# Attention kernel on eight cores: second-pass scores and exponentials in half steps of one bank

## The chip, the cores and the metric

One Trainium2 chip, eight cores, one launch. Each core works alone on one batch and one quarter of its 1024 tokens. The metric is the device time of the slowest core in microseconds. Before the change it is 341.91 us, the median of three runs (341.56 to 342.31).

## The reference, cut to what matters

Four blocks are added to x in turn: a cross attention without heads, a small expert block, a cross attention with 16 heads, and a feed-forward block. The change touches only the third one:

```python
x = x + _L1_xattn_ref(_layernorm(x), ctx_1024, ctx_1024, mask, Wq, bq, Wk, bk, Wv, bv, Wo, bo)
# inside, heads of depth 32, 2048 keys:
logits = einsum('bhqd,bhkd->bhqk', q, k) / sqrt(32) + mask * -1e9
attn = softmax(logits, axis=-1)
out = einsum('bhqk,bhkd->bhqd', attn, v)
```

## The kernel before, in words

A core has 256 queries and 2048 keys. The 16 heads are taken in four quads of four. Softmax needs the greatest logit of each query row, so the kernel goes over the scores twice.

The **first pass** makes scores with queries on the partitions, one tile of 128 queries by 512 keys (one PSUM bank) with one matmul (line 1102), and VectorE reduces the tile to its row maximum (`part_max`, line 1238). A quad has 32 such tiles. From the maxima VectorE makes a row shift, TensorE turns it (line 1267), and VectorE writes it into `q_aug` (line 1193). Quads 1 to 3 are covered here, 96 tiles. Quad 0 was done earlier, in the stage before.

The **second pass** makes the scores again with keys on the partitions, and with mask and shift folded into the contraction. It has 64 steps, 16 to a quad, each for 128 keys. One step is four matmuls, one for each head of the quad, 114 rows by 256 queries (line 1296), into two PSUM banks. ScalarE turns both banks into `exps` with one instruction of 1024 columns (line 1159). Then TensorE multiplies them with the values (line 1308, sixteen matmuls of 32 columns in the record for two steps), and with a matrix of ones for the denominators (line 1315), after GpSimd (in the last quad VectorE) has added two steps into a `pair_sum` (line 1137, in the last quad lines 1199 and 1203).

The order on TensorE is written out by hand. Two steps are one **period** p, of 32: step 2p, the first-pass tiles of place 0, step 2p+1, the tiles of place 1, then the values and sums of period p-1 (a visit), then the tiles of place 2. `QUAD1_SLOTS` and `LATER_SLOTS` (lines 1003 and 1004) say how many tiles each period takes in the three places. The keys of `LATER_SLOTS` count from the first period of a quad, so that key -2 is period 6 for quad 2 and period 14 for quad 3. The tiles by period are 5 in periods 0 to 4, 4 in period 5, then 2, 3, 3, 4, 5, 5, 5, 5 in periods 6 to 13, the same again in periods 14 to 21, and none from 22 on. `LED = 3` tiles stand ahead of period 0. In period 7, 15 and 23 the turn of the next quad's shift stands at the head of place 0.

PSUM has eight banks. First-pass tiles go round three of them, `FIRST = (0, 1, 4)`: a tile waits until VectorE has read the tile three before it. The second-pass steps go round two pairs, `SECOND = (2, 5)`, banks 2 and 3 and banks 5 and 6: step g waits for the exponential of step g-2. Bank 7 takes the values and sums of a quad, bank 4 the sums of the last quad, when no first-pass tile is left. `exps` has four slots (`P_SLOTS`), so the exponential of step g also waits for the values of step g-4 and the pair sum that holds them.

At the second period of a quad (9, 17 and, for quad 2's heads, 25) VectorE also computes the reciprocals of the denominators of the quad before, in four pieces (`inverse`, line 1213) between its tiles. They wait for ScalarE's copy of bank 7 (line 1151).

The names that the change touches: `FIRST`, `SECOND`, `LED`, `LATER_SLOTS`, `second` in `tensor` (lines 1286 to 1298), the loop over g in `scalar` (lines 1153 to 1160), and every wait that counts `second_done` or `exp_done`.

Of the kernel before, what the change touches and what calls it, by code (L numbers as in the profile page):

```python
# [12 lines left out]
ACT = mybir.ActivationFunctionType  # L13
# [6 lines left out]
OWN = SQ // QUARTERS  # L20
# [5 lines left out]
KT = SK // P  # L26
# [6 lines left out]
HPQ = P // HD  # L33
# [112 lines left out]
STEPS = QUADS * KT  # L146
HEAD_SLOTS = 10
FIRST_TILES = HPQ * QT * NCH
NM = HPQ * QT
P_SLOTS = 4  # L150
# [7 lines left out]
def cols(c):  # L158
    return slice(c * P, (c + 1) * P)
# [125 lines left out]
def first_stage(nc, d, s, sh, m, sem):  # L285
# [528 lines left out]
    def tensor(pe):  # L814
# [65 lines left out]
        for step in ORDER:  # L880
# [104 lines left out]
            elif kind == "query1":  # L985
# [13 lines left out]
LAST_SUMS = [(j, j + 1) for j in range(PERIODS - QP, PERIODS, 2)]  # L999
LAST_PAIR = PERIODS - 1  # L1000
POOL_PAIRS = PERIODS - QP
LED = 3
QUAD1_SLOTS = {p: (2, 2, 1) for p in range(6)}
LATER_SLOTS = {-2: (0, 1, 1), -1: (1, 1, 1), 0: (1, 1, 1), 1: (1, 2, 1), 2: (2, 2, 1), 3: (2, 2, 1), 4: (2, 2, 1),
               5: (2, 2, 1)}
TURN_PERIOD = QP - 1

# [1 line left out]
def first_pass_order():  # L1009
# [5 lines left out]
    for u in range(1, QUADS):  # L1015
        start = (u - 1) * QP
        tiles = [("tile", u, h, t, n) for h in range(HPQ) for t in range(QT) for n in range(NCH)]
        slots = QUAD1_SLOTS if u == 1 else LATER_SLOTS
        places = [(start + p, place) for p, counts in slots.items() for place, n in enumerate(counts) for _ in range(n)]
        if u == 1:  # L1020
            before, tiles = tiles[:LED], tiles[LED:]
        assert len(places) >= len(tiles)
# [6 lines left out]
def second_stage(nc, d, s, sh, m, sem):  # L1029

    ps = sh.ps
    FIRST, SECOND, BOTH, LAST_SUM = (0, 1, 4), (2, 5), 7, 4
    k_aug, q_aug, v_sb, probs, pair_sum, o_all = m.k_aug, m.q_aug, m.v_sb, m.exps, m.pair_sum, m.o_all
    part_max, row_max, shift_hi, shift = m.part_max, m.row_max, m.shift_hi, m.shift
    ones, ident, inverse, both = m.ones, m.ident, m.inverse, m.bo0
# [4 lines left out]
    first_done, first_read = sem("first_done"), sem("first_read")  # L1040
    shift_step, shift_moved = sem("shift_step"), sem("shift_moved")
    second_done, exp_done, values_done = sem("second_done"), sem("exp_done"), sem("values_done")
# [8 lines left out]
    sh.first_count = len(first_order)  # L1051
    SHIFT_STEPS = 4

    def pair_ready(j):

        return (pair_added, j + 1) if j < POOL_PAIRS else (pair_by_dve, j - POOL_PAIRS + 1)
# [9 lines left out]
    def load_head(sp, head):  # L1066

        quad, rows, slot = head // HPQ, slice(head % HPQ * HD, (head % HPQ + 1) * HD), head % HEAD_SLOTS
        if head >= HEAD_SLOTS:
            sp.wait_ge(second_done, KT * ((head - HEAD_SLOTS) // HPQ + 1))  # L1070
        else:
            sp.dma_start(k_aug[slot][K_MASK:K_ROWS, :].bitcast(F32), s["mask"]).then_inc(head_loaded[slot], 16)
            sp.dma_start(k_aug[slot][K_SHIFT:K_MASK, :].rearrange("l (n q) -> l n q", n=NCH).bitcast(F32),
                         m.rows[HD:HD + SHIFT_ROWS, :].unsqueeze(1).to_broadcast([SHIFT_ROWS, NCH, 512])
                         ).then_inc(head_loaded[slot], 16)
        for i, half in enumerate((0, 1, 0)):
            sp.dma_start(k_aug[slot][i * HD:(i + 1) * HD, :].bitcast(F32), s["k"][half, quad, rows, :]
                         ).then_inc(head_loaded[slot], 16)
# [52 lines left out]
    def gpsimd(pool):  # L1131
        for j in range(POOL_PAIRS + SCALE_AT + 1):
            if j < POOL_PAIRS:
                pool.wait_ge(exp_done, 2 * j + 2)
                if j >= 2:
                    pool.wait_ge(*pair_used(j - 2))
                nc.gpsimd.tensor_tensor(pair_sum[j % 2][:, :, :], probs[2 * j % P_SLOTS][:, :, :],  # L1137
                                        probs[(2 * j + 1) % P_SLOTS][:, :, :], ALU.add).then_inc(pair_added, 1)
            if j % QP == SCALE_AT and j >= QP:
                u = j // QP - 1  # L1140
                pool.wait_ge(inverted, CHUNKS * (u + 1))
                pool.wait_ge(both_moved, u + 1)
                nc.gpsimd.tensor_tensor(o_all[:, u, :], both[:, 0:OWN], inverse[:, :], ALU.mult).then_inc(o_scaled, 1)

    def scalar(act):
        def move_both(u):
            act.wait_ge(values_done, (u + 1) * KT)
            act.wait_ge(sums_done, (u + 1) * QP)
            if u > 0:
                act.wait_ge(o_scaled, u)  # L1150
            nc.scalar.activation(both[:, :], ps[:, BOTH, :], ACT.Copy).then_inc(both_moved, 1)

        for g in range(STEPS):
            act.wait_ge(second_done, g + 1)
            if g >= P_SLOTS:
                act.wait_ge(values_done, g - P_SLOTS + 1)
                act.wait_ge(*pair_ready((g - P_SLOTS) // 2))
            at = SECOND[g % 2]
            nc.scalar.activation(probs[g % P_SLOTS][:, :, :].rearrange("p (a b) q -> p a (b q)", a=2),  # L1159
                                 ps[:, at:at + 2, :], ACT.Exp).then_inc(exp_done, 1)  # L1160
            if g % 2 == 1 and g >= KT:
                u, at = g // KT - 1, g % KT // 2
                if at == MOVE_AT:
                    move_both(u)
                elif at == BIAS_AT:
                    act.wait_ge(o_scaled, u + 1)
                    nc.scalar.activation(o_all[:, u, :], o_all[:, u, :], ACT.Identity, bias=m.bv1[:, u:u + 1]
                                         ).then_inc(o_biased, 1)

    def vector(dve):  # L1170
# [23 lines left out]

        def add_pairs(j):

            dve.wait_ge(exp_done, 2 * j + 2)
            dve.wait_ge(*pair_used(j - 2))
            v.tensor_tensor(pair_sum[j % 2][:, :, :], probs[2 * j % P_SLOTS][:, :, :],
                            probs[(2 * j + 1) % P_SLOTS][:, :, :], ALU.add).then_inc(pair_by_dve, 1)  # L1200
            if j % 2 == 1:
                dve.wait_ge(*pair_ready(j))
                v.tensor_tensor(pair_sum[j % 2][:, :, :], pair_sum[(j - 1) % 2][:, :, :], pair_sum[j % 2][:, :, :], ALU.add
                                ).then_inc(group_added, 1)
# [56 lines left out]
    def tensor(pe):  # L1261
        mm = nc.tensor.matmul
# [23 lines left out]
        def second(g):  # L1286
            u, kt = divmod(g, KT)
            if kt == 0 and u > 0:
                pe.wait_ge(first_read, first_at[("turn", u)] + 1)
            if g >= 2:  # L1290
                pe.wait_ge(exp_done, g - 1)
            else:
                pe.wait_ge(shift_moved, 1)
                pe.wait_ge(sh.act_done, ACT_AT[("v", NCH - 1, CT - 1)])
            for h in range(HPQ):
                last = mm(ps[:, SECOND[g % 2] + h // 2, h % 2 * OWN:(h % 2 + 1) * OWN],  # L1296
                          k_aug[(u * HPQ + h) % HEAD_SLOTS][:, cols(kt)], q_aug[u][:, h, :], start=True, stop=True)
            last.then_inc(second_done, 1)

        def values(g):  # L1300
            u, kt = divmod(g, KT)
            if kt == 0:
                pe.wait_ge(sh.act_done, ACT_AT[("v", NCH - 1, CT - 1)])
                if u > 0:
                    pe.wait_ge(both_moved, u)
            pe.wait_ge(exp_done, g + 1)
            for h in range(HPQ):
                last = mm(ps[h * HD:(h + 1) * HD, BOTH, 0:OWN], v_sb[kt // CT][:, kt % CT, (u * HPQ + h) * HD:(u * HPQ + h + 1) * HD],  # L1308
                          probs[g % P_SLOTS][:, h, :], start=(kt == 0), stop=(kt == KT - 1), skip_group_check=True)
            last.then_inc(values_done, 1)  # L1310
# [28 lines left out]
        def last_visit():  # L1339

            values(STEPS - 2)
            pe.wait_ge(*pair_ready(LAST_PAIR - 1))
            add_up(pair_sum[(LAST_PAIR - 1) % 2], LAST_SUM, 0, False, False)
            add_up(probs[(STEPS - 2) % P_SLOTS], LAST_SUM, 0, False, False)
            pe.wait_ge(exp_done, STEPS)
            add_up(probs[(STEPS - 1) % P_SLOTS], LAST_SUM, 0, False, True).then_inc(sums_done, 1)
            values(STEPS - 1)

# [22 lines left out]
def third_stage(nc, d, out, sh, m, sem):  # L1371

    ps = sh.ps
# [90 lines left out]
    def tensor(pe):  # L1464
        mm = nc.tensor.matmul
# [3 lines left out]
        for t in range(QT):  # L1469
            for k in range(QUADS):  # L1470
                if k == QUADS - 1:
                    pe.wait_ge(sh.last_step, 3 * t + 3)
                last = mm(ps[:, ROWS[t], :], o_all[:, k, cols(t)], m.w["wo1"][:, k, :], start=(k == 0),  # L1473
                          stop=(k == QUADS - 1))
            last.then_inc(proj_done, 1)

        def turn(t):
            pe.wait_ge(ln_done, t + 1)
            if t == 0:
                pe.wait_ge(sh.exp_done, STEPS)  # L1480
            else:
                pe.wait_ge(cols_ready[t - 1], 2)
            for c in range(CT):
                last = nc.tensor.transpose(ps[:, TURN[c // HALF], c % HALF * P:(c % HALF + 1) * P], xn[:, t, cols(c)],
                                           ident[:, :])
                if c % HALF == HALF - 1:
                    last.then_inc(turned, 1)
# [134 lines left out]
```

## Time and profile before

| | |
|---|---|
| median of three runs | 341.91 us |
| profiled execution, its own time | 342.0 us |
| its span, slowest core (core 1) | 340.2 us |
| spans of the other cores | 338.8 to 339.8 us |
| granted TensorE clock, every core | 1.000 |
| busy share PE, DVE, ACT, POOL | 96%, 65%, 44%, 34% |
| second stage, core 1 | 199.9 to 309.0 us |

All rows are of core 1. PE is TensorE's matmul, PEld its weight load, DVE is VectorE, ACT ScalarE, POOL GpSimd. A row of the timeline has the start, the time from the start of the first to the end of the last instruction merged in it, the engine, line, operation, names, shapes and count, and in brackets the idle time before it and what ended that. Matmuls overlap, so what one group costs TensorE is read from its start to the start of the next group. L with a number is a line of the kernel before.

### The profile page before, as it was taken

How to read it: one execution, taken by the hardware profiler on the slowest of the kernel's cores; microseconds unless marked ns; L12 is line 12 of the kernel's file. 1: busy time of each engine (PE TensorE's matmuls, PEld its weight loads, DVE VectorE, ACT ScalarE, POOL GpSimd, SP SyncE). 2: the span in 40 equal slices, each digit the busy share in tenths (PEclk: the TensorE clock that was granted, in tenths of full speed). 3: DMA queues.
4: the chain of work that ended last, by engine and by line, in shares of the span. 5: the costliest groups of instructions: out<-in, count | busy, mean ns of one | idle time of the engine just before them, and what ended most of it. 6: DMA issues, size and time to landing. Idle time of an engine off the chain costs nothing.

```text
span 340.2 us, 6286 instructions; the slowest of 8 cores (338.8 to 340.2 us)
## 1 busy us (share of the span) xinstructions
PE 325.6 (96%) x2373; PEld 256.0 (75%) x2373; DVE 221.3 (65%) x380; ACT 149.1 (44%) x234; POOL 115.2 (34%) x97
## 2 busy tenths in 40 slices
PE   1999999999999999999999999999999999999896
PEld 1798989898899987777888766667667666664795
DVE  5483855588737862644558898888877983885411
ACT  1373514304926451141311134566556555982463
POOL 5020301000760266560300007667657658200400
PEclk9999999999999999999999999999999999999999
DMA  6999999495999299850836119109505960000001
GB/s 171 312 313 297 107 218 346 106 212 143 122 251 220 101 189 215 201 106 0 176 94 144 54 52 191 31 18 228 131 0 142 308 204 0 2 2 0 4 15 49
DMA packets 24046, 46.56 MB, mean 137 GB/s; under 512 B 4778, under 2 KB 7850, under 8 KB 22332
## 3 DMA queue, kind: packets, MB, share of 16 engines
q1 hardware_dynamic: 23724, 46.14, 57.0%
q8 instruction: 20, 0.33, 0.4%
q14 instruction: 10, 0.08, 0.1%
q10 hardware_dynamic: 292, 0.01, 0.1%
HBM read 34.03 MB, written 8.93 MB: 126 GB/s over the span
## 4 chain that ended last, share of the span: by engine, by line
PE 88%; DVE 5%; POOL 2%; issue 1%; DMA 1%; ACT 1%; SPq 0%; DVEq 0%; POOLq 0%
PE ps L165 21%; PE ps L917 12%; PE ps L1102 9%; PE ps L1308 8%; PE ps L1296 8%; PE ps L877 7%; PE ps L951 7%; PE ps L1315 3%; DVE part_max L1238 3%; PE ps L894 3%; PE ps L1509 2%; PE ps L1503 2%; PE ps L1473 2%; PE ps L849 1%; DMA xs<-in_x 1%
## 5 line engine op out<-in xcount | busy, mean ns | idle before, releaser
L1159 ACT ACTIVATE exps<-ps 128x1024 f32<-128x1024 f32 x64 | 62.5, 1024 | 40.4 <-PE ps L1296 40.4
L1137 POOL TENSOR_TENSOR pair_sum<-exps,exps 128x1024 f32<-128x1024 f32 x24 | 57.3, 2386 | 65.3 <-ACT exps L1159 65.3
L1238 DVE TENSOR_REDUCE part_max<-ps 128x1 f32<-128x512 f32 x96 | 61.2, 680 | 12.6 <-PE ps L1102 12.2
L1102 PE MATMUL ps<-k_aug,q_aug 114*128 114x512 f32 x128 | 48.2, 430 | 1.8 <-DVE part_max L1238 0.9
L917 PE MATMUL ps<-w_kv,ctxT 128*128 128x512 f32 x192 | 48.5, 396 | 0.0
L165 PE MATMUL ps<-ctxT,w_kv 128*128 128x512 f32 x192 | 45.0, 391 | 0.0
L917 PEld LDWEIGHTS ps<-w_kv,ctxT 128*128 128x128 f32 x192 | 35.8, 188 | 8.5 <-issue 0.5
L1296 PEld LDWEIGHTS ps<-q_aug,k_aug 114*128 114x128 f32 x256 | 36.9, 188 | 6.8 <-issue 2.5
L165 PEld LDWEIGHTS ps<-ctxT,w_kv 128*128 128x128 f32 x192 | 35.6, 188 | 7.3
L1296 PE MATMUL ps<-q_aug,k_aug 114*128 114x256 f32 x256 | 40.2, 286 | 0.0
L1102 PEld LDWEIGHTS ps<-k_aug,q_aug 114*128 114x128 f32 x128 | 23.0, 188 | 16.0 <-DVE part_max L1238 12.2
L1308 PE MATMUL ps<-exps,v_sb 128*32 128x256 f32 x512 | 34.4, 385 | 0.0
L588 ACT ACTIVATE v_sb<-ps 128x512 f32<-128x512 f32 x16 | 9.5, 596 | 48.1 <-PE ps L917 48.1
L585 ACT ACTIVATE k_part<-ps,bk 128x512 fp32r<-128x512 f32 x16 | 10.9, 686 | 31.5 <-PE ps L165 28.7
L165 PEld LDWEIGHTS ps<-folded,ctxT 128*128 128x128 f32 x192 | 23.4, 189 | 0.2
L165 PE MATMUL ps<-folded,ctxT 128*128 128x258 f32 x192 | 23.5, 282 | 0.0
L785 DVE TENSOR_REDUCE early_max<-ps 128x1 f32<-128x1024 f32 x16 | 19.5, 1224 | 5.2 <-PE ps L1102 5.2
L1308 PEld LDWEIGHTS ps<-exps,v_sb 128*32 128x32 f32 x512 | 13.5, 109 | 12.4 <-issue 4.9
L737 DVE SCALAR_TENSOR_TENSOR k_part<-ps,bk,k_part 128x512 fp32r<-128x512 f32 x16 | 11.8, 739 | 16.9 <-ACT k_part L585 15.6
L951 PE MATMUL ps<-exps_high,ctx_high 128*128 128x258 f32 x64 | 18.3, 285 | 0.0
L951 PE MATMUL ps<-exps_high,ctx_low 128*128 128x258 f32 x64 | 18.1, 282 | 0.0
L951 PE MATMUL ps<-exps_low,ctx_high 128*128 128x258 f32 x64 | 18.0, 282 | 0.0
(199 smaller groups left out, 488.7 us busy)
## 6 DMA issues: line engine op xcount, KB each, us to landing
k_aug<-scratch_k SPq DMA_DIRECT2D x48, 256.0 KB
scratch_k<-k_part SPq DMA_DIRECT2D x32, 256.0 KB, 8.9
stage<-in_ctxT SPq DMA_DIRECT2D x4, 1024.0 KB, 16.9
stage<-in_ctx SPq DMA_DIRECT2D x4, 1024.0 KB, 9.3
q_aug<-q_part SPq DMA_DIRECT2D x48, 32.0 KB, 1.9
k_aug<-rows SPq DMA_DIRECT2D x10, 128.0 KB
w_q_v<-in_wq0T SPq DMA_DIRECT2D x4, 256.0 KB, 7.1
w_k<-in_wk SPq DMA_DIRECT2D x1, 1024.0 KB, 10.8
```

The lines of the kernel that those rows point to most:

```text
L165: last = nc.tensor.matmul(out, w, x, start=(k == 0), stop=(k == len(pairs) - 1))
L737: v.scalar_tensor_tensor(out=k_part[1][slot % K_SLOTS][:, :], in0=ps[:, bank(step), :], scalar=bk1[:, step[2]:step[2] + 1], in1=k_part[0][ ...
L785: v.tensor_reduce(m.early_max[:, i // 2, i % 2:i % 2 + 1], ps[:, at:at + 2, :].rearrange("p n k -> p (n k)"), AX_X, ALU.max).then_inc(dve_ ...
L877: last = mm(out, w, x, start=(k == 0), stop=(k == len(pairs) - 1))
L917: last = mm(out, w, x, start=(j == 0), stop=(j == len(pairs) - 1))
L951: last = mm(ps[:, c, 0:NT], rows[a][:, k, cols(c)], exps[b][:, k, :], start=(n + k + i == 0), stop=(n == NCH - 1 and k == CT - 1 and i == ...
L1102: return nc.tensor.matmul(out, q_aug[u][:, h, cols(t)], k_aug[(u * HPQ + h) % HEAD_SLOTS][:, n * 512:(n + 1) * 512], start=True, stop=True)
L1137: nc.gpsimd.tensor_tensor(pair_sum[j % 2][:, :, :], probs[2 * j % P_SLOTS][:, :, :], probs[(2 * j + 1) % P_SLOTS][:, :, :], ALU.add).then_ ...
L1159: nc.scalar.activation(probs[g % P_SLOTS][:, :, :].rearrange("p (a b) q -> p a (b q)", a=2), ps[:, at:at + 2, :], ACT.Exp).then_inc(exp_do ...
L1238: v.tensor_reduce(part_max[:, h * QT + t, n:n + 1], ps[:, bank, :], AX_X, ALU.max).then_inc(first_read, 1)
L1296: last = mm(ps[:, SECOND[g % 2] + h // 2, h % 2 * OWN:(h % 2 + 1) * OWN], k_aug[(u * HPQ + h) % HEAD_SLOTS][:, cols(kt)], q_aug[u][:, h, : ...
L1308: last = mm(ps[h * HD:(h + 1) * HD, BOTH, 0:OWN], v_sb[kt // CT][:, kt % CT, (u * HPQ + h) * HD:(u * HPQ + h + 1) * HD], probs[g % P_SLOTS ...
```

## The change

Scores and exponentials of the second pass go in half steps: two matmuls into one bank, then one exponential of 512 columns. The half steps go round three single banks, 2, 3 and 5, so a half step waits for the exponential of the half step three before it. The bank that this leaves over, 6, joins the first-pass ring, which has four banks now: 0, 1, 4, 6. In the last quad, when no first-pass tile is left, half steps go round six banks. `second_done` and `exp_done` count half steps, and the waits on them are doubled. One more first-pass tile stands ahead of period 0, so that period 5 has three beside it. The slots of the later quads become 3, 3, 4, 3, 4, 5, 5, 5 in place of 2, 3, 3, 4, 5, 5, 5, 5: in each quad one tile moves to two periods before its start and one to its first period. No arithmetic is added or taken away; ScalarE has 128 exponentials of half the width in place of 64.

```diff
-LED = 3
+LED = 4
 QUAD1_SLOTS = {p: (2, 2, 1) for p in range(6)}
-LATER_SLOTS = {-2: (0, 1, 1), -1: (1, 1, 1), 0: (1, 1, 1), 1: (1, 2, 1), 2: (2, 2, 1), 3: (2, 2, 1), 4: (2, 2, 1),
+LATER_SLOTS = {-2: (1, 1, 1), -1: (1, 1, 1), 0: (1, 2, 1), 1: (1, 1, 1), 2: (1, 2, 1), 3: (2, 2, 1), 4: (2, 2, 1),
                5: (2, 2, 1)}
...
-    FIRST, SECOND, BOTH, LAST_SUM = (0, 1, 4), (2, 5), 7, 4
+    FIRST, SECOND, BOTH, LAST_SUM = (0, 1, 4, 6), (2, 3, 5), 7, 4
+    LAST_RING, LAST_FROM = (2, 3, 5, 0, 1, 6), 2 * (STEPS - KT)
...
+    def half_bank(i):
+        return LAST_RING[(i - LAST_FROM) % len(LAST_RING)] if i >= LAST_FROM else SECOND[i % len(SECOND)]
+
+    def half_bank_used(i):
+        return next((j for j in range(i - 1, -1, -1) if half_bank(j) == half_bank(i)), None)
...
         for g in range(STEPS):
-            act.wait_ge(second_done, g + 1)
             if g >= P_SLOTS:
                 act.wait_ge(values_done, g - P_SLOTS + 1)
                 act.wait_ge(*pair_ready((g - P_SLOTS) // 2))
-            at = SECOND[g % 2]
-            nc.scalar.activation(probs[g % P_SLOTS][:, :, :].rearrange("p (a b) q -> p a (b q)", a=2),
-                                 ps[:, at:at + 2, :], ACT.Exp).then_inc(exp_done, 1)
+            for half in range(2):
+                act.wait_ge(second_done, 2 * g + half + 1)
+                nc.scalar.activation(probs[g % P_SLOTS][:, 2 * half:2 * half + 2, :].rearrange("p b q -> p (b q)"),
+                                     ps[:, half_bank(2 * g + half), :], ACT.Exp).then_inc(exp_done, 1)
...
-            if g >= 2:
-                pe.wait_ge(exp_done, g - 1)
-            else:
+            if g == 0:
                 pe.wait_ge(shift_moved, 1)
                 pe.wait_ge(sh.act_done, ACT_AT[("v", NCH - 1, CT - 1)])
-            for h in range(HPQ):
-                last = mm(ps[:, SECOND[g % 2] + h // 2, h % 2 * OWN:(h % 2 + 1) * OWN],
-                          k_aug[(u * HPQ + h) % HEAD_SLOTS][:, cols(kt)], q_aug[u][:, h, :], start=True, stop=True)
-            last.then_inc(second_done, 1)
+            elif g == STEPS - KT:
+                pe.wait_ge(first_read, sh.first_count)
+            for half in range(2):
+                used = half_bank_used(2 * g + half)
+                if used is not None:
+                    pe.wait_ge(exp_done, used + 1)
+                for h in (2 * half, 2 * half + 1):
+                    last = mm(ps[:, half_bank(2 * g + half), h % 2 * OWN:(h % 2 + 1) * OWN],
+                              k_aug[(u * HPQ + h) % HEAD_SLOTS][:, cols(kt)], q_aug[u][:, h, :], start=True, stop=True)
+                last.then_inc(second_done, 1)
```

## Rows read from the trace of the kernel before

**Rows 1.** The page, part 4: the chain that ended last, by engine.
```profile
PE 88%; DVE 5%; POOL 2%; issue 1%; DMA 1%; ACT 1%; SPq 0%; DVEq 0%; POOLq 0%
```

**Rows 2.** Busy time by stretch: stretch, length, busy us of PE, PEld, DVE, ACT, POOL, clock.
```profile
223.30:241.06 17.76, 17.31 (x182) 11.40 (x179) 14.95 (x25) 10.34 (x11) 12.89 (x6) 1.00 0.69 155
241.06:252.62 11.56, 11.56 (x113) 7.64 (x112) 9.53 (x15) 6.26 (x7) 7.27 (x5) 1.00 0.17 38
...
281.79:287.48 5.69, 5.36 (x67) 3.27 (x65) 2.52 (x6) 3.88 (x4) 4.07 (x3) 1.00 0.00 0
```

**Rows 3.** Timeline of PE, period 2, five tiles; the next period starts at 212.13.
```profile
208.28 0.64 PE L1296 MATMUL ps<-q_aug,k_aug 114*128 114x256 f32 x4
208.75 0.63 PE L1102 MATMUL ps<-k_aug,q_aug 114*128 114x512 f32 x2
...
209.70 0.73 PE L1102 MATMUL ps<-k_aug,q_aug 114*128 114x512 f32 x2
210.36 1.07 PE L1308 MATMUL ps<-exps,v_sb 128*32 128x256 f32 x16
211.25 0.61 PE L1315 MATMUL ps<-pair_sum,ones 128*32 128x256 f32 x8
211.79 0.50 PE L1102 MATMUL ps<-k_aug,q_aug 114*128 114x512 f32 x1
```

**Rows 4.** Timeline of PEld: period 2, then period 23.
```profile
209.93 0.19 PEld L1102 LDWEIGHTS ps<-k_aug,q_aug 114*128 114x128 f32 x1 [0.16 <-DVE part_max L1238]
...
211.79 0.19 PEld L1102 LDWEIGHTS ps<-k_aug,q_aug 114*128 114x128 f32 x1 [0.41 <-DVE part_max L1238]
...
284.25 0.53 PEld L1296 LDWEIGHTS ps<-q_aug,k_aug 114*128 114x128 f32 x4 [0.41 <-issue]
```

**Rows 5.** Timeline of PE and ACT, period 8, one tile in each place.
```profile
229.83 0.63 PE L1296 MATMUL ps<-q_aug,k_aug 114*128 114x256 f32 x4
...
231.00 0.40 PE L1102 MATMUL ps<-k_aug,q_aug 114*128 114x512 f32 x1
231.32 1.07 PE L1308 MATMUL ps<-exps,v_sb 128*32 128x256 f32 x16
...
230.49 1.94 ACT L1159 ACTIVATE exps<-ps 128x1024 f32<-128x1024 f32 x2 [1.44 <-PE ps L1296]
```

**Rows 6.** Timeline of PE in period 10, and of DVE in period 9.
```profile
238.02 0.40 PE L1102 MATMUL ps<-k_aug,q_aug 114*128 114x512 f32 x1
238.86 0.50 PE L1102 MATMUL ps<-k_aug,q_aug 114*128 114x512 f32 x1 [0.45 <-DVE part_max L1238]
...
235.73 0.54 DVE L1213 RECIPROCAL inverse<-bo 128x64 f32<-128x64 f32 x1
```

**Rows 7.** Last quad: the chain (start, us, what), then timelines of PEld and ACT.
```profile
290.13 1.15 PE ps L1296 x8
...
292.28 1.29 PE ps L1296 x8
...
292.83 0.53 PEld L1296 LDWEIGHTS ps<-q_aug,k_aug 114*128 114x128 f32 x4
...
290.84 1.94 ACT L1159 ACTIVATE exps<-ps 128x1024 f32<-128x1024 f32 x2
```

**Rows 8.** Timeline of DVE, periods 0 and 1.
```profile
200.55 7.26 DVE L1238 TENSOR_REDUCE part_max<-ps 128x1 f32<-128x512 f32 x12
```

**Rows 9.** ScalarE by width: duration ns min/median/max; the last is the page's group.
```profile
L588 ACT ACTIVATE v_sb<-ps x16: 573/598/601, 122.1 to 199.2; 128x512 f32<-128x512 f32 x16
...
L585 ACT ACTIVATE k_part<-ps,bk x16: 665/688/692, 29.4 to 94.8; 128x512 fp32r<-128x512 f32 x16
...
L1159 ACT ACTIVATE exps<-ps 128x1024 f32<-128x1024 f32 x64 | 62.5, 1024 | 40.4 <-PE ps L1296 40.4
```

**Rows 10.** Timeline of PE, period 23: values and sums of period 22.
```profile
285.50 1.07 PE L1308 MATMUL ps<-exps,v_sb 128*32 128x256 f32 x16
286.91 0.64 PE L1315 MATMUL ps<-pair_sum,ones 128*32 128x256 f32 x8 [0.34 <-POOL pair_sum L1137]
```

More of the change, by code:

```diff
@@ L1069, in load_head @@
         if head >= HEAD_SLOTS:
-            sp.wait_ge(second_done, KT * ((head - HEAD_SLOTS) // HPQ + 1))
+            sp.wait_ge(second_done, 2 * KT * ((head - HEAD_SLOTS) // HPQ + 1))
         else:
@@ L1133, in gpsimd @@
             if j < POOL_PAIRS:
-                pool.wait_ge(exp_done, 2 * j + 2)
+                pool.wait_ge(exp_done, 2 * (2 * j + 2))
                 if j >= 2:
@@ L1195, in add_pairs @@
         def add_pairs(j):
-            dve.wait_ge(exp_done, 2 * j + 2)
+            dve.wait_ge(exp_done, 2 * (2 * j + 2))
             dve.wait_ge(*pair_used(j - 2))
@@ L1305, in values @@
                     pe.wait_ge(both_moved, u)
-            pe.wait_ge(exp_done, g + 1)
+            pe.wait_ge(exp_done, 2 * (g + 1))
             for h in range(HPQ):
@@ L1344, in last_visit @@
             add_up(probs[(STEPS - 2) % P_SLOTS], LAST_SUM, 0, False, False)
-            pe.wait_ge(exp_done, STEPS)
+            pe.wait_ge(exp_done, 2 * STEPS)
             add_up(probs[(STEPS - 1) % P_SLOTS], LAST_SUM, 0, False, True).then_inc(sums_done, 1)
@@ L1479, in turn @@
             if t == 0:
-                pe.wait_ge(sh.exp_done, STEPS)
+                pe.wait_ge(sh.exp_done, 2 * STEPS)
             else:
```

## The prediction

> **What bounds the kernel now.** I read the chain of work first: TensorE holds 88% of it [rows 1], at the full clock throughout [rows 2]. Then the busy time by stretch. The change works only between 200 and 309 us, and there PE is busy all of the time except in two stretches: the one around the reciprocals (17.31 of 17.76) and the one before the last quad (5.36 of 5.69) [rows 2]. VectorE has 9.53 of 11.56 us in a run of full periods, ScalarE 6.26. So TensorE is the bound, and the question is only how much of its time is stall inside groups that count as busy. For that I read the timeline from start to start.
>
> A full period of five tiles costs [rows 3]: a step 0.47, two tiles 0.47 (0.235 each), a step 0.47, two tiles 0.66, the values 0.89, the sums 0.54, a tile 0.34, in all 3.85. One tile ahead of the values takes 0.32 [rows 5], so two should take 0.235 + 0.32 = 0.56; the other 0.10 is the weight load that waits for VectorE's maximum, the idle 0.16 in [rows 4]. The 0.34 of the tile after the sums (0.235 + 0.10) also stands beside a wait for VectorE, 0.41, but the same 0.41 stands before a step after the sums in period 23, where no tile is left [rows 4]. I take it as the price of going from 32-column matmuls back to full ones, which stays.
>
> The Trainium skill says so too, against the releaser that the profile names: a change of tiling mode, not only of tile, drains TensorE (TensorEngine Tiling (Array Packing), section Key Properties). By the named releaser the sum would gain the 0.10 as well.
>
> **The change, part by part.** The sum is made for the profiled execution, 342.0 us, of which 340.2 is the span and 1.8 lies around it; it stands 0.1 above the median of 341.9.
>
> *First-pass ring of four, in full periods.* The 0.10 goes. Before, ten periods have it (2 to 5, 11 to 13, 19 to 21): -1.0.
>
> *The stall behind the reciprocals.* In period 10 the second tile of place 1 starts 0.84 after the first instead of 0.235, and its own matmul takes 0.50 instead of 0.40 [rows 6]: 0.71 lost. Period 18 shows the same, both together -1.4. Why it should go: four reciprocals add about 0.45 each to VectorE in period 9 (0.54 less the overlap with the next [rows 6]), 1.8 us beside four tiles at 0.605 (7.26/12 [rows 8]). After the change periods 9 and 10 have 3 and 4 tiles: VectorE needs 7 x 0.605 to 0.68 + 1.8 = 6.0 to 6.6 us, TensorE has over 7, and the fourth bank takes what lags. What is late next is TensorE itself.
>
> *The lead.* The first tile ahead of period 0 is one tile (0.235) that period 5 no longer has, -0.24. VectorE works without a gap from 200.55 to 207.8 [rows 8], so periods 0 and 1 go at its pace: tile 13 is read at 200.6 + 13 x 0.605 = 208.4, and period 2 starts where it did. That part costs and gains nothing.
>
> *Last quad.* With six banks no half step waits. Steps after the sums or values take 1.15 without a wait and 1.29 with one, where the second step's first weight load starts only at 292.83, 0.05 after the exponential before it ended (290.84 + 1.94 = 292.78) [rows 7]. There are three of the second kind (periods 26, 29, 31): -0.45. ScalarE's halves are 0.60 long and start 0.49 apart (below): 2.0 us a period against TensorE's 2.36 on average, so it keeps up.
>
> *The new wait.* In the ring of three the last half step of a period (I call the four H0 to H3) needs the bank of H0, its own period's first. An exponential starts 0.66 after its step's first matmul (229.83 to 230.49 [rows 5]); H0 is complete two matmuls sooner, 0.235, so at 0.43. A half of 512 columns isn't in the trace as an exponential. ScalarE's copy of 128x512 takes 0.598, its biased, rounded form 0.688 [rows 9]; two whole exponentials in a row take 1.94, so start 0.92 apart. I take 0.60: (1.024 - 0.598)/512 is 0.83 ns a column, which leaves 0.17 fixed, and the copy reads PSUM and writes the same type. H3 can load weights at 0.43 + 0.60 + 0.05 = 1.08, and its matmul counts from 0.11 later, 1.19, since a load that waited isn't hidden (0.50 against 0.40 [rows 6]). Without a wait H3 would start at 0.47 + 0.235 n + 0.235, with n tiles in place 0. The stall is then 0.49 for n = 0, 0.25 for n = 1, 0.02 for n = 2. Queued behind it on TensorE are the tiles of place 1 and the visit, so the whole period shifts; VectorE and GpSimd wait no longer than that.
>
> The new slots have n = 1 in periods 6, 8, 9, 10, 14, 16, 17, 18: 8 x 0.25 = +2.0. Periods 7 and 15 have the turn as well, which takes 0.1: 2 x 0.15 = +0.3. Full periods: 10 x 0.02 = +0.2. Periods 22 and 23 have no tile: +0.49 and, with the turn and the 0.10 after the sums, +0.38. But the sums in period 23 wait for GpSimd now: they start at 286.91, and 0.89 after the values' start at 285.50 would be 286.39, so they are 0.52 late [rows 10]. TensorE's own delay covers that: +0.49 + 0.38 - 0.52 = +0.35. After the move of bank 7 (0.60 on ScalarE) H0's exponential starts some 0.03 later in periods 9 and 17: +0.06.
>
> *The moved tiles* cost 0.235 wherever they stand: 0. Their heads are loaded long before. Waits and signals added to the matmuls: a tile of 512 columns carries four waits and costs 0.235, a step of 1024 columns carries one and costs 0.47, so a wait that is already met costs 0; a reading error of 0.01 in each of the 64 steps would be 0.6 either way. ScalarE's 64 more instructions lie in its idle time of over 1 us a period.
>
> Sum: -1.0 - 1.4 - 0.24 - 0.45 = -3.1, and +2.0 + 0.3 + 0.2 + 0.35 + 0.06 = +2.9. Net -0.2: 342.0 - 0.2 = 341.8, and by the median 341.7 to 341.8. I say 341.8.
>
> **The rivals.**
>
> *A, the ring of three never stalls*, for instance because H3's place is later than I place it. For it: ScalarE idles 1.44 us before the exponential of period 8 [rows 5]. Against: that idle time lies before H0, and the wait is one period's own H0 to H3. It gives -3.1 with about -0.1 for the last pair sum: 341.9 - 3.2 = 338.7.
>
> *B, a half exponential takes longer than the copy* (slower). Place: the path H0, exponential, H3 in the 22 periods before the last quad where it decides. Price: at 0.688 [rows 9] each pays 0.09 more, 22 x 0.09 = +2.0: 343.8. It makes the kernel measurably slower from about 0.64 us on. For it: the bank ring has no slack with two tiles (0.02). Against: the whole exponential lies on the copy's line.
> [...]
>
> *C, the backlog of the reciprocals stays* (slower): three places of period 9 are still mixed with them, and if VectorE comes to period 11 late, the 1.4 are not gained: 343.2.
>
> *D, the 0.10 of full periods is the switch to the values, not VectorE* (the ring of four doesn't do what it says): +1.0, 342.8. Against: period 8's 0.32.
>
> *E, the 0.10 after the sums is VectorE's*, as the profile names it: 20 periods, -2.0, 339.8. Against: the 0.41 without a tile in period 23.
>
> **How the numbers follow.** Forecast 0.50 (its own range 341.1 to 342.6), A 0.14, B 0.13, C 0.08, D 0.10, E 0.05. The range takes in B and E and leaves out A: 339.6 to 343.8. About 0.2% (0.7 us) is what can be told from no change. Faster: A, E and 0.09 of the forecast, 0.28. Slower: B, C, D, 0.31. Within: 0.41.
>
> **What would show it.** In the profile after: the half exponential's mean (0.60 by me); one weight load of a second-pass step that waits for an exponential in each of periods 6 to 10 and 14 to 18, with these periods 3.65, 3.5, 3.75, 3.55, 3.75 long; full periods 3.77; no wait for VectorE in period 10 and 18; period 22 at 2.95; 1.15 for every pair of steps in the last quad. If the stretch of the three full periods stays at 11.56, D is right; if periods 6 to 10 take under 17.3, A; if they take over 18.7, B or C, and the length of the exponential tells which.

## The result and the profile after

The changed kernel takes 343.49 us (median of six runs) against 341.81 us before on the same chips. One of the six, at 385.8 us, had a lower granted clock on four cores; the other five have a median of 343.40, and the ratio, 1.0045 (95% interval 1.0031 to 1.0059), leaves that one out. The change makes the kernel slower by 1.5 to 1.7 us. I had forecast 341.8 and "no change". The slowest core of the profiled run is core 7, with a span of 341.5 us.

The second stage alone, from period 0's first matmul to the first matmul of the stage behind it (line 1473 before, 1488 after), grew from 108.3 to 109.6 us on every core. The other 0.3 lies ahead of it, where one more tile stands: on core 6 the tiles ahead of period 0 take 1.10 us (four of them) in place of 0.81 (three). The busy time by stretch (stretch, length, busy us of PE, PEld, DVE, ACT, POOL, clock, DMA share, GB/s) shows where. The stretches are periods 6 to 10, 11 to 13, and 22 and 23, the same three as in [rows 2]:

```profile
222.87:241.48 18.61, 18.35 (x182) 11.81 (x179) 15.35 (x24) 10.94 (x21) 12.46 (x6) 1.00 0.66 149
241.48:253.07 11.59, 11.59 (x112) 7.84 (x111) 9.53 (x15) 6.59 (x13) 7.83 (x5) 1.00 0.16 35
...
283.09:289.25 6.16, 5.68 (x66) 3.49 (x65) 2.52 (x6) 4.13 (x8) 3.94 (x3) 1.00 0.00 0
```

Periods 6 to 10 went from 17.76 to 18.61, although the stall behind the reciprocals is gone. The three full periods kept their length (11.56, 11.59), and 22 and 23 went from 5.69 to 6.16.

The timeline of PE in period 8 (one tile in place 0, two in place 1) answers to [rows 5]. Below it stand H3's two weight loads and ScalarE:

```profile
230.20 0.63 PE L1311 MATMUL ps<-q_aug,k_aug 114*128 114x256 f32 x4
230.66 0.40 PE L1113 MATMUL ps<-k_aug,q_aug 114*128 114x512 f32 x1
230.90 0.97 PE L1311 MATMUL ps<-q_aug,k_aug 114*128 114x256 f32 x4
231.70 0.63 PE L1113 MATMUL ps<-k_aug,q_aug 114*128 114x512 f32 x2
232.26 0.42 PE L1323 MATMUL ps<-exps,v_sb 128*32 128x256 f32 x4
...
231.36 0.30 PEld L1311 LDWEIGHTS ps<-q_aug,k_aug 114*128 114x128 f32 x2 [0.27 <-ACT exps L1170]
...
230.71 2.07 ACT L1170 ACTIVATE exps<-ps 128x512 f32<-128x512 f32 x4 [1.54 <-PE ps L1311]
```

From the start at 230.90 to the next group at 231.70 are 0.80 us; four matmuls without a wait take 0.47. The weight load that stands idle is the third of the step's four, H3's first, and an exponential releases it. That is the forecast wait, but it costs 0.33 where I had 0.25. The reason is in the last row: H0's exponential starts 0.51 after the period's first matmul, not 0.43. The exponential itself is not longer than I took it (the profile's page, part 5; count, busy us, mean ns):

```profile
L1170 ACT ACTIVATE exps<-ps 128x512 f32<-128x512 f32 x128 | 66.4, 606 | 37.4 <-PE ps L1311 36.8
```

A full period, against [rows 3], has its second step now at 0.57 and the two tiles ahead of the values at 0.55, in place of 0.47 and 0.66:

```profile
209.04 0.73 PE L1311 MATMUL ps<-q_aug,k_aug 114*128 114x256 f32 x4
209.61 0.62 PE L1113 MATMUL ps<-k_aug,q_aug 114*128 114x512 f32 x2
210.16 1.07 PE L1323 MATMUL ps<-exps,v_sb 128*32 128x256 f32 x16
```

So the ring of four did take VectorE's 0.10 away, and H3 puts another 0.10 in its place. Against [rows 6], the two tiles ahead of period 10's values take 0.56, with no wait. Against [rows 7], the steps of period 26 are back at 1.14 (294.01 to the values at 295.15):

```profile
239.15 0.63 PE L1113 MATMUL ps<-k_aug,q_aug 114*128 114x512 f32 x2
239.71 1.07 PE L1323 MATMUL ps<-exps,v_sb 128*32 128x256 f32 x16
...
294.01 1.21 PE L1311 MATMUL ps<-q_aug,k_aug 114*128 114x256 f32 x8
295.15 1.07 PE L1323 MATMUL ps<-exps,v_sb 128*32 128x256 f32 x16
```

**What was left to explain** is 0.08 us at the start of H0's exponential, in each of the 22 periods ahead of the last quad but the first two. In the trace H0's exponential starts 0.40 after the start of its last matmul from period 2 on, and 0.32 in periods 0 and 1, whose steps have no wait for values and pair sums. The kernel before has 0.32 wherever ScalarE is not still busy with the exponential before. The change also reordered ScalarE's three waits: the scores (`second_done`) came first and now come last. In the trace's record of instructions the wait written first rides on the exponential itself and the two others stand in a wait instruction of their own, ahead of it. Before, that instruction was long through when the scores came. Now it is the one that waits for the scores, and the exponential is issued after it: in period 8 the wait instruction stands at 230.63, 0.32 after the last matmul's start, and the exponential at 230.71.

### The profile page after: what moved, and what is told of

It reads as the page before. It is cut to its first block, busy times and chain, and to the rows that moved or that the text cites. A ratio compares the mean times of both kernels' runs of the same rounds, so it can differ in the third digit from the quotient of the medians.

```text
span 341.5 us, 6349 instructions; the slowest of 8 cores (340.7 to 341.5 us)
## 1 busy us (share of the span) xinstructions
PE 327.3 (96%) x2373; PEld 257.5 (75%) x2373; DVE 222.2 (65%) x380; ACT 152.8 (45%) x298; POOL 115.1 (34%) x97
## 4 chain that ended last, share of the span: by engine, by line
PE 91%; ACT 3%; DVE 3%; DMA 1%; POOL 1%; issue 1%; DVEq 0%; ACTq 0%
PE ps L165 21%; PE ps L917 12%; PE ps L1323 9%; PE ps L1113 9%; PE ps L1311 9%; PE ps L877 7%; PE ps L951 7%; PE ps L1330 4%; PE ps L894 3%; PE ps L1524 2%; PE ps L1518 2%; PE ps L1488 2%; ACT exps L1170 2%; PE ps L849 1%; DMA xs<-in_x 1%; POOL oT_low L487 1%
## 5 line engine op out<-in xcount | busy, mean ns | idle before, releaser
L1170 ACT ACTIVATE exps<-ps 128x512 f32<-128x512 f32 x128 | 66.4, 606 | 37.4 <-PE ps L1311 36.8
L1113 PE MATMUL ps<-k_aug,q_aug 114*128 114x512 f32 x128 | 46.9, 421 | 0.8 <-issue 0.6
L1311 PEld LDWEIGHTS ps<-q_aug,k_aug 114*128 114x128 f32 x256 | 38.5, 188 | 10.2 <-ACT exps L1170 6.3
L1311 PE MATMUL ps<-q_aug,k_aug 114*128 114x256 f32 x256 | 44.3, 294 | 1.0 <-ACT exps L1170 0.5
```

What stands on the lines that cost most here:

```text
L1113: return nc.tensor.matmul(out, q_aug[u][:, h, cols(t)], k_aug[(u * HPQ + h) % HEAD_SLOTS][:, n * 512:(n + 1) * 512], start=True, stop=True)
L1170: nc.scalar.activation(probs[g % P_SLOTS][:, 2 * half:2 * half + 2, :].rearrange("p b q -> p (b q)"), ps[:, half_bank(2 * g + half), :], A ...
L1311: last = mm(ps[:, half_bank(2 * g + half), h % 2 * OWN:(h % 2 + 1) * OWN], k_aug[(u * HPQ + h) % HEAD_SLOTS][:, cols(kt)], q_aug[u][:, h, ...
```

## The experiments

All ratios are to the kernel before, on the same chip. The runs are called e1 to e8, e10 and e11.

**The order of the waits (e1).**

```diff
-            if g >= P_SLOTS:
-                act.wait_ge(values_done, g - P_SLOTS + 1)
-                act.wait_ge(*pair_ready((g - P_SLOTS) // 2))
             for half in range(2):
                 act.wait_ge(second_done, 2 * g + half + 1)
+                if half == 0 and g >= P_SLOTS:
+                    act.wait_ge(values_done, g - P_SLOTS + 1)
+                    act.wait_ge(*pair_ready((g - P_SLOTS) // 2))
```

> The changed kernel with one edit on ScalarE: of the three waits ahead of a step's first half exponential, the one for the scores (second_done) stands first again, as in the kernel before, and not last. Theory 1 (order of the waits): the wait written first rides on the exponential itself, the others go into an instruction ahead of it, and with second_done among these the exponential of H0 starts 0.08 us later (0.396 after its last matmul's start against 0.318), which the 22 periods ahead of the last quad pay in full through H3's wait. Expected: the exponential starts 0.32 after the matmul, the stall at H3 is 0.25 with one tile in place 0 and 0.02 with two, full periods take 3.77 instead of 3.84, and the time falls by 22 x 0.08 = 1.7 us, to 341.8. Theory 2 (the half step itself: a signal given in the middle of four matmuls comes later): the order changes nothing, 343.5, full periods stay at 3.84.

Measured: 341.9 us, ratio 0.9997 (0.9988 to 1.0006), which is the kernel before. ScalarE and PE in period 8, slowest core:

```profile
230.30 2.06 ACT L1170 ACTIVATE exps<-ps 128x512 f32<-128x512 f32 x4 [1.46 <-PE ps L1311]
...
229.86 0.64 PE L1311 MATMUL ps<-q_aug,k_aug 114*128 114x256 f32 x4
230.34 0.39 PE L1113 MATMUL ps<-k_aug,q_aug 114*128 114x512 f32 x1
230.57 0.88 PE L1311 MATMUL ps<-q_aug,k_aug 114*128 114x256 f32 x4
231.29 0.63 PE L1113 MATMUL ps<-k_aug,q_aug 114*128 114x512 f32 x2
```

The exponential starts 0.44 after the first matmul and the step with H3 takes 0.72, a stall of 0.25. Full periods are 3.74 to 3.80 long, and the stage takes 107.8 us in place of 109.6. Theory 1 holds and theory 2 falls: the place of one wait, which touches no data, costs the change's whole loss.

**The same order in whole steps (e7).** The kernel before with `second_done` moved behind the other two waits:

```diff
-            act.wait_ge(second_done, g + 1)
             if g >= P_SLOTS:
                 act.wait_ge(values_done, g - P_SLOTS + 1)
                 act.wait_ge(*pair_ready((g - P_SLOTS) // 2))
+            act.wait_ge(second_done, g + 1)
```

> The kernel before, whole steps, with one edit: second_done last among ScalarE's three waits, as the change has it. If the order costs 0.08 us at each exponential whatever its width, the exponentials of whole steps start 0.40 instead of 0.32 after the last matmul's start, but only the places where something waits for them pay: the three steps of 1.29 in the last quad become 1.37, some of 1.15 become 1.18, period 23 is 0.08 longer. 342.2 to 342.4, and ten full periods stay at 3.85. If the 0.08 belongs to half steps, the trace and the time are those of the kernel before, 341.9.

Measured: 342.19 us, ratio 1.0004 (0.9994 to 1.0013), too little to tell by the clock. The trace tells: from step 4 on, exponentials that find ScalarE idle start 0.40 after the last matmul's start, and the stage is 108.6 us long instead of 108.3. Periods 0 to 22 are as before. Period 23 goes from 3.23 to 3.31, and period 26's two steps take 1.37 (291.99 to 293.36) in place of 1.29:

```profile
291.99 1.44 PE L1296 MATMUL ps<-q_aug,k_aug 114*128 114x256 f32 x8
293.36 0.85 PE L1308 MATMUL ps<-exps,v_sb 128*32 128x256 f32 x12
```

The 0.08 is the order's and not the half step's. It costs only where something waits for the exponential.

**The size of the wait at H3, from both sides (e3, e11).** The changed kernel, with one tile moved into place 0 in periods 6 to 10 and 14 to 18 (e3), and then with one moved out (e11):

```diff
-LATER_SLOTS = {-2: (1, 1, 1), -1: (1, 1, 1), 0: (1, 2, 1), 1: (1, 1, 1), 2: (1, 2, 1), 3: (2, 2, 1), ...
+LATER_SLOTS = {-2: (2, 0, 1), -1: (2, 0, 1), 0: (2, 1, 1), 1: (2, 0, 1), 2: (2, 1, 1), 3: (2, 2, 1), ...
```

> The changed kernel with the same number of tiles in every period, but two of them in place 0 in periods 6 to 10 and 14 to 18 (the places (1,1,1) become (2,0,1), the places (1,2,1) become (2,1,1)); the order of the waits is as in the changed kernel. If H3 waits for its own period's H0, one more tile between them takes 0.23 off each of eight stalls of 0.33 and the 0.22 off periods 7 and 15: -2.2 us, 341.3. If instead the exponentials' pace or VectorE bounds these periods, the wait comes back in another place and the time stays near 343.5.

Measured: 341.27 us, ratio 0.9982 (0.9973 to 0.9991). Period 8 goes from 3.84 to 3.60, period 7 from 3.61 to 3.38. The step with H3 takes 0.59 in place of 0.80 (PE, period 8):

```profile
230.76 0.75 PE L1311 MATMUL ps<-q_aug,k_aug 114*128 114x256 f32 x4
231.35 0.39 PE L1113 MATMUL ps<-k_aug,q_aug 114*128 114x512 f32 x1
```

```diff
+LATER_SLOTS = {-2: (0, 2, 1), -1: (0, 2, 1), 0: (0, 3, 1), 1: (0, 2, 1), 2: (0, 3, 1), 3: (2, 2, 1), ...
```

> The changed kernel, same number of tiles in each period, but none in place 0 in periods 6 to 10 and 14 to 18 (the tile moves to place 1; the turn stays in periods 7 and 15). A test of the size of the wait at H3 from the other side of e3: its stall should grow by the 0.235 of the tile that is gone, from 0.33 to 0.57, in all ten periods: +2.4 us on 343.5, 345.8. If the stall is set by something else than the work between H0 and H3, the time stays at 343.5.

That chip granted most of its cores a lower clock (364.5 us), so there is no time to compare; core 0 had the full clock (1.000) all along. Its stage takes 112.0 us against 109.6, +2.4, and periods 6 to 10 each grew by 0.23. PE in its period 8:

```profile
230.54 0.87 PE L1311 MATMUL ps<-q_aug,k_aug 114*128 114x256 f32 x6
231.71 0.51 PE L1311 MATMUL ps<-q_aug,k_aug 114*128 114x256 f32 x2 [0.30 <-ACT exps L1170]
```

H3 starts 1.17 after H0 whatever stands between them (by the weight load's start 231.36 - 230.20 = 1.16 in the changed kernel). Every tile in place 0 fills 0.235 of that.

**The ring given back (e4).** Half steps in four banks, first-pass tiles in three:

```diff
-LED = 4
+LED = 3
...
-    FIRST, SECOND, BOTH, LAST_SUM = (0, 1, 4, 6), (2, 3, 5), 7, 4
-    LAST_RING, LAST_FROM = (2, 3, 5, 0, 1, 6), 2 * (STEPS - KT)
+    FIRST, SECOND, BOTH, LAST_SUM = (0, 1, 4), (2, 3, 5, 6), 7, 4
+    LAST_RING, LAST_FROM = (2, 3, 5, 6, 0, 1), 2 * (STEPS - KT)
```

> The changed kernel with the bank given back: half steps go round four single banks (2, 3, 5, 6), first-pass tiles round three (0, 1, 4), three tiles ahead of period 0; slots and six banks in the last quad as in the change. If the price of the change is the ring of three alone, no half step waits in the first three quads: full periods 3.85 with VectorE's 0.10, periods 6 to 10 as long as their tiles (3.4, 3.4, 3.5, 3.3, 3.5), no stall behind the reciprocals (-1.4), 1.15 in the last quad (-0.45): 339.9. If half steps cost something by themselves (64 more exponentials, more waits and signals on TensorE), it is above 340.4, in the extreme above 341.8.

Measured: 339.9 us, ratio 0.9941 (0.9927 to 0.9955). Half steps as such cost nothing: the periods ahead of the last quad are as long as in e2 below, which has whole steps and the same slots. Periods 6 to 10, then 11 to 13:

```profile
223.21:240.25 17.04, 17.04 (x182) 11.35 (x179) 15.09 (x25) 10.93 (x21) 11.93 (x6) 1.00 0.66 153
240.25:251.80 11.55, 11.55 (x113) 7.65 (x111) 9.52 (x15) 6.59 (x13) 8.20 (x5) 1.00 0.22 50
```

**The slots alone (e2).** The kernel before with the new `LATER_SLOTS` and nothing else.

> The kernel before with the new LATER_SLOTS alone; whole steps, rings and the lead as before. If the stall behind the reciprocals is a matter of how many tiles stand beside them, the rings have no part in it: period 10 and 18 lose their 0.71 us each, the full periods keep their 0.10 of VectorE wait (3.85), and the time is 341.8 - 1.4 = 340.4. If VectorE's backlog only moves on to later periods without the fourth bank, periods 11 and 19 grow and the time stays within 0.4 us of 341.8.

Measured: 340.4 us, ratio 0.9956 (0.9943 to 0.9968). The same two stretches are 17.04 and 11.55:

```profile
223.13:240.17 17.04, 17.04 (x182) 11.34 (x179) 15.12 (x25) 10.29 (x11) 11.96 (x6) 1.00 0.67 152
240.17:251.72 11.55, 11.55 (x112) 7.67 (x111) 9.52 (x15) 6.31 (x7) 8.15 (x5) 1.00 0.23 51
```

The stall of 0.71 in periods 10 and 18 is gone with three banks as well as with four. This one line, which moves two tiles a quad ahead, is worth 1.5 us by the ratio, and the change had buried it.

**Towards a faster kernel.** First the two cures together, the order of e1 and the places of e3 (e5).

> The changed kernel with both edits so far: second_done first among ScalarE's waits, and two tiles in place 0 in periods 6 to 10 and 14 to 18. The two act on the same wait at H3. If the model of that wait (0.43 to the exponential, 0.60 for it, 0.05 and 0.11 behind it, less 0.08 by the order) is right, the stalls left there are 0.02, and 0.49 and 0.38 in the periods without tiles: from e3's 341.3 another 22 x 0.08 = 1.7 us are gained, 339.5 to 339.6. If the two gains overlap (the first takes the stall that the second would), it is above 340.2.

Measured: 339.55 us, ratio 0.9934 (0.9921 to 0.9947). The two add up. Full periods stand at 3.76 (11.31 for three), which whole steps (e2) or four score banks (e4) don't reach (11.55):

```profile
222.60:239.72 17.12, 17.12 (x183) 11.77 (x179) 15.26 (x24) 10.97 (x21) 12.25 (x6) 1.00 0.64 149
239.72:251.03 11.31, 11.31 (x113) 7.71 (x112) 9.53 (x15) 6.58 (x13) 8.11 (x5) 1.00 0.25 56
```

Then, on top of e5, the ring of six banks two periods earlier (e6):

```diff
-    LAST_RING, LAST_FROM = (2, 3, 5, 0, 1, 6), 2 * (STEPS - KT)
+    LAST_RING, LAST_FROM = (3, 5, 2, 0, 1, 6), 2 * (STEPS - KT - 4)
...
             for half in range(2):
+                if 2 * g + half == LAST_FROM + 3:
+                    pe.wait_ge(first_read, sh.first_count - 1)
```

> e5 with the ring of six banks from period 22 on instead of 24, since no first-pass tile is left there (the fourth half step of period 22 also waits until VectorE has read the last tile). Period 22 should go from 2.95 to 2.5, and period 23 from 3.06 to 3.2, as it then waits for GpSimd's pair sum as in the kernel before: -0.3 to -0.4, 339.2. If GpSimd alone sets both periods, no change against e5.

Measured: 339.17 us, ratio 0.9922 (0.9909 to 0.9935). It is the lowest median of all, but its interval overlaps e5's, so the time alone doesn't show it faster than e5, and the periods did not move as I had it. Periods 22 and 23 take 2.81 and 2.77 in place of 2.95 and 3.06, and period 24 gives more than half of it back: 2.91 against 2.63. GpSimd's pair sums of the slowest core show why:

```profile
282.00 2.38 POOL L1148 TENSOR_TENSOR pair_sum<-exps,exps 128x1024 f32<-128x1024 f32 x1 [1.39 <-ACT exps L1170]
284.92 2.38 POOL L1148 TENSOR_TENSOR pair_sum<-exps,exps 128x1024 f32<-128x1024 f32 x1 [0.54 <-ACT exps L1170]
```

The second ends at 287.30, and the sums of period 24 start at 287.35. The stage is only some 0.2 us shorter than e5's (105.5 against 105.7); the difference of 0.38 between the medians is more than the trace explains.

**Two misses (e8, e10).** e4 with e1's order and the tiles of a full period placed (2, 1, 2) (e8):

> From e4 (half steps in four banks, first-pass tiles in three): second_done first, and the full periods' five tiles placed (2,1,2) instead of (2,2,1). The 0.10 of a full period is paid since the fourth tile comes before VectorE has read the first. With one tile moved behind the sums, a tile always finds its bank read: full periods 3.75 instead of 3.85, ten of them -1.0, and 0.1 from the order in period 23: 338.9. If the 0.10 were the switch from full matmuls to those of 32 columns, full periods stay at 3.85 and the time at 339.8.

Measured: 339.56 us, ratio 0.9938 (0.9923 to 0.9953), 0.3 below e4 where I expected 1.0, with intervals that overlap; the stage is 105.8 us long against e4's 106.4. Full periods stay at 3.84 in most places. The wait is still VectorE's, so it is not the switch, but it moved from ahead of the values to the second tile of place 0 (PE: 0.59 in place of 0.47; PEld names the releaser):

```profile
212.18 0.75 PE L1113 MATMUL ps<-k_aug,q_aug 114*128 114x512 f32 x2
212.77 0.62 PE L1311 MATMUL ps<-q_aug,k_aug 114*128 114x256 f32 x4
...
212.43 0.19 PEld L1113 LDWEIGHTS ps<-k_aug,q_aug 114*128 114x128 f32 x1 [0.18 <-DVE part_max L1249]
```

Four tiles come close together there, two behind the sums and two in place 0, and the fourth waits for the first whatever the places are called. I had spaced them and put the first tile's maximum too early.

And e5 with quad 3's last two tiles in period 22 (e10):

```diff
+LAST_SLOTS = {**LATER_SLOTS, 4: (2, 1, 1), 5: (2, 1, 1), 6: (2, 0, 0)}
```

> e5 with two of quad 3's tiles moved from periods 20 and 21 (four each in place of five) into place 0 of period 22, which had none. H3 of period 22 stalls 0.49 there without tiles; two tiles need 0.47, so the period should stay at 2.95 while periods 20 and 21 become 3.52 in place of 3.76: -0.47, 339.1. If VectorE is then late with the shift, whose turn stands in period 23, period 23 grows and takes it back: 339.5.

Its chip granted a mean clock of 0.91, and all that was missing was missing ahead of this stage, so 359.67 us stands against 360.42 for the kernel before there, ratio 0.9984 (0.9967 to 1.0002). The stage itself ran at full clock and takes 106.4 us, 0.7 more than e5's. Period 22 stayed at 2.95 and periods 20 and 21 shrank to 3.52, as expected, but period 23 took 4.36. The rival of the expectation came true, for a reason of its own: the copy at 300.49 takes 2.31 instead of 0.17, and the last section shows what runs beside it (DVE, then PE):

```profile
300.28 0.17 DVE L1197 TENSOR_SCALAR shift_hi<-row_max 128x8 fp32r<-128x8 f32 x1
300.49 2.31 DVE L1199 COPY shift<-shift_hi 128x8 f32<-128x8 f32 x1
...
303.01 0.29 PE L1279 MATMUL ps<-ident,shift 128*112 128x128 f32 x1 [1.49 <-DVE shift L1200]
```

## Why the prediction was wrong, step by step

- **What bounds the stage**: right. TensorE is the bound, and each stall read from start to start added to the time.
- **First-pass ring of four** (-1.0): right, 0.66 became 0.55, and rival D falls. The sign that I had set for D, a stretch of full periods that stays at 11.56, came all the same (11.59): it can't tell D from a new wait of the same 0.10, only the rows from start to start can. With the new wait at 0.02, in e1, three such periods take 11.31. **The stall behind the reciprocals** (-1.4): right in size (4.47 became 3.84 with one tile less, 0.235, and 0.33 of H3's wait added). What takes it away is the slots, as e2 shows; the fourth bank, which I gave a part, isn't needed.
- **The lead** (-0.24): right. Period 5 went from 3.50 to 3.27, and what the fourth tile costs ahead of period 0 comes back in period 0 (3.37 to 3.11).
- **Last quad** (-0.45): right, 1.13 to 1.15 everywhere, and period 31 to the end of the stage 4.74 instead of 4.89. ScalarE kept up.
- **The price of going back from 32-column matmuls** (0.10 stays): right. The tile after the sums still takes 0.34 with four banks, so E falls. That the switch of the matmuls' width is what costs it rests on the 0.41 without a tile; no run took it away.
- **The new wait**: the mechanism, its place and its dependence on the tiles in place 0 were right; the size was off. The failed step is "H0 is complete two matmuls sooner, 0.235, so at 0.43". It took the start of an exponential from the kernel before, where the scores' wait rides on the exponential, and did not read in the diff that the wait had moved behind two others. It is 0.51. H3's stall is 0.57, 0.33 and 0.10 for none, one and two tiles, not 0.49, 0.25 and 0.02; 22 x 0.08 = 1.76 us, and e1 gets back 1.8 of the stage and 343.49 - 341.9 = 1.6 of the time.
- **"ScalarE's 64 more instructions lie in its idle time"** is true and was no answer: the idle time lies ahead of H0, and it is the start behind it that counts. The sum for the waits was made on TensorE alone.
- **The rivals.** B named the path and the price per 0.01 us (22 times), but for a longer exponential. That is refuted: 0.606 on average against my 0.60. C falls: in period 10 the only wait put down to VectorE is the 0.41 after the sums, and the period is as long as period 8 (3.84). A falls, as H3 does wait. Periods 6 to 10 took 18.61, just under the 18.7 that I had set as the sign of B or C, though neither was the cause: the length of a stretch doesn't tell which term of the path has grown.
- **The length of a half**, 0.606 for my 0.60, was the right row's. The Trainium skill (ScalarE: Activation LUTs, section Rules for kernel authors) gives about 0.3 us and 0.83 ns an element for an ACTIVATE that has its bias as a [128,1] operand, by estimate 0.73 for 512 columns. The trace is near that for the form with a bias operand, 0.688 [rows 9]; the exponential has no such operand, and this is no price for it.
- With the order put back, the forecast holds, and not only in the sum: e1 has 341.9 for my 341.8, periods 6 to 10 at 3.62, 3.52, 3.76, 3.52 and 3.76 for my 3.65, 3.5, 3.75, 3.55 and 3.75, and period 22 at 2.95. The terms nearly cancelled (+3, -3), so one left-out term of 0.08 a period decided the sign.

## What to carry to other kernels

A ring of one-bank halves is safe only where a whole exponential with its start and release (here 1.17 us from a half step's first matmul to the one that reuses its bank) fits between the two uses; put independent work exactly there. Write the wait that comes last in time as the first of an instruction's waits (seen here on ScalarE), and read a diff for the order of waits as for the operations. Time each part of a bundle alone: here one line of slots was worth 1.5 us, and the rest hid it.

## What was not expected of the hardware

**The order of waits.** On ScalarE, the same three waits cost 0.08 us more per instruction when the one that is met last is written last (0.40 against 0.32 from the start of the last matmul), in whole steps and in halves.

**Small instructions on VectorE beside GpSimd's add.** Of the four small instructions of a shift, `shift_hi` and the copy behind it (0.17 us each) take far longer now and then, on all eight cores at the same place in the program: 1.47 us in quad 1's shift before the change, 2.0 after it, 1.95 and again 2.31 in e10. Each time one of GpSimd's pair sums is running, and the small instruction ends 0.02 to 0.04 us after that add has ended, on every core of every run. In e10 the add ends at 302.76 and the copy at 302.80:

```profile
300.41 2.35 POOL L1149 TENSOR_TENSOR pair_sum<-exps,exps 128x1024 f32<-128x1024 f32 x1 [1.13 <-ACT exps L1171]
```

In e8, where the add had only 0.3 us left, `shift_hi` takes 0.32. No copy or `shift_hi` that started with more than 0.2 of an add ahead of it kept its 0.17. The maximum over `part_max` just ahead of them keeps its 0.19 beside a running add. So these two instructions end only when the add has ended, and a schedule should not let them meet it. In quad 1 the delay lies beside other work; in e10's period 23 TensorE waited for it. No run was made to test this by moving the add, and why the maximum is not held stays open.
